# Context products of a pair of query blocks: two row groups of the bank, issued in turn, and a ScalarE copy for each block

**Trace summary.** How to read it: one execution, slowest core, us unless ns; L and a number is a source line. 1 busy time by engine, 2 the same in 40 slices (tenths; PEclk the granted TensorE clock), 3 DMA queues, 4 the chain that set the end, 5 groups by cost and what they waited for, 6 DMA issues and landing times. The chain is left out here.

```text
span 1143.2 us, 26300 instructions
## 1 busy us (share of the span) xinstructions
PE 1070.3 (94%) x8570; PEld 883.3 (77%) x8570; DVE 976.4 (85%) x1897; ACT 709.3 (62%) x1766; POOL 544.8 (48%) x952
## 2 busy tenths in 40 slices
PE   5899999999878989999999999998888999999998
PEld 4688888888655678788788878887866888888886
DVE  7699999999877887998989898764726999999997
ACT  5556666666555575756667666677746566666664
POOL 4232222222126776876667778879722322222221
PEclk9899999999977889999999999999959999999999
DMA  2467767776502101001110111110003777777773
GB/s 59 94 144 149 157 149 156 149 156 150 108 23 70 41 21 61 23 25 41 42 42 21 42 42 42 55 57 5 5 8 85 153 158 147 158 147 158 147 158 90
DMA packets 83016, 101.06 MB, mean 88 GB/s; under 512 B 57136, under 2 KB 70640, under 8 KB 74992
## 3 DMA queue, kind: packets, MB, share of 16 engines
q1 hardware_dynamic: 81872, 99.38, 39.0%
q10 hardware_dynamic: 1056, 0.52, 0.2%
HBM read 97.36 MB, written 2.51 MB: 87 GB/s over the span
## 5 line engine op out<-in xcount | busy, mean ns | idle before, releaser
L387 ACT ACTIVATE silu_f<-bank 128x512 f32<-128x512 f32 (+1 forms) x264 | 158.1, 599 | 164.1 <-PE bank L595 94.0
L264 POOL CAST whi<-raw 128x256 fp32r<-128x256 f32 (+1 forms) x128 | 65.2, 509 | 371.9 <-issue 215.7
L593 PE MATMUL bank<-xhi,whi 128*128 128x512 f32 x520 | 205.8, 396 | 6.2 <-DVE act_f L506 4.7
L521 DVE TENSOR_TENSOR act_f<-gated_f,mask_f 128x512 f32<-128x512 f32 x256 | 194.4, 759 | 19.8 <-DVE gated_f L509 5.9
L595 PE MATMUL bank<-xhi,wlo 128*128 128x512 f32 x520 | 204.6, 393 | 0.0
L594 PE MATMUL bank<-xlo,whi 128*128 128x512 f32 x520 | 204.5, 393 | 0.0
L397 ACT ACTIVATE ahi_f<-act_f 128x512 fp32r<-128x512 f32 (+1 forms) x264 | 166.9, 632 | 56.2 <-DVE act_f L521 41.1
L527 DVE TENSOR_TENSOR alo_f<-act_f,ahi_f 128x512 fp32r<-128x512 f32 (+1 forms) x264 | 184.3, 698 | 2.0 <-ACT ahi_f L397 1.6
L509 DVE TENSOR_TENSOR gated_f<-silu_f,bank 128x512 f32<-128x512 f32 x256 | 173.5, 678 | 8.7 <-PE bank L595 8.7
L1650 PE MATMUL bank<-ctab,hot 128*128 128x128 f16 x2048 | 129.1, 222 | 9.2 <-DVE G L1531 7.7
L1132 POOL TENSOR_TENSOR tmp<-G,trig 128x128 f32<-128x128 f32 x240 | 133.1, 584 | 4.1 <-DVE G L1531 3.8
(11 more groups left out here) (211 smaller groups left out, 1984.1 us busy)
## 6 DMA issues: line engine op xcount, KB each, us to landing
mask_f<-mask_dram_f SPq DMA_DIRECT2D x124, 512.0 KB, 6.2
idxb<-idx_dram SPq DMA_DIRECT2D x30, 512.0 KB, 3.7
raw<-n_ffn_expert_gate_k_dram SPq DMA_DIRECT2D x64, 64.0 KB, 5.8
raw<-in_ffn_expert_up_k_dram SPq DMA_DIRECT2D x64, 64.0 KB, 5.5
raw<-n_ffn_expert_down_k_dram SPq DMA_DIRECT2D x64, 64.0 KB, 5.2
cwin<-cpad SPq DMA_DIRECT2D x80, 16.0 KB, 2.1
mask_dram_f<-weightT_f SPq DMA_DIRECT2D x4, 256.0 KB, 3.0
out_dram<-xs SPq DMA_DIRECT2D x4, 256.0 KB, 2.7
```

The source lines that it names most:

```text
L387: act_e.activation(silu[m % 2][rows, :], gate_ps[m % 2][rows, :], ACT.Silu).then_inc(silu_done, 1)
L521: dve.tensor_tensor(act[m % 2][:, :], gated[m % 2][:, :], mask[slot][:, c * CHUNK:(c + 1) * CHUNK], ALU.mult).then_inc(masked_done, 1)
L593: pe.matmul(out, whi[slot][rows, i, :], hi[rows, :], start=first, stop=False)
```

**Old kernel.**

- time, median of 3 runs: 1144.37 us (1142.85 to 1144.41)
- profiled execution: 1144.97 us, span 1143.2 us
- granted TensorE clock, mean: 0.963
- TensorE (PE) busy: 1070.3 us, 94%
- weight load (PEld) busy: 883.3 us, 77%
- VectorE (DVE) busy: 976.4 us, 85%
- ScalarE (ACT) busy: 709.3 us, 62%
- GpSimd (POOL) busy: 544.8 us, 48%

**Reference program.**

```python
x = x + 0.5 * _L0_ffn_ref(_layernorm(x), ...)
x = x + _L0_attn_ref(_layernorm(x), ...)
x = x + 0.5 * _L0_ffn_ref(_layernorm(x), ...)

# _L0_attn_ref, per block of 128 queries
c_kv = x @ W_dkv                                   # 32 wide
I = jnp.where(local[None], jnp.inf, I)             # the 64 nearest keys are always taken
_, idx = jax.lax.top_k(I, kk)                      # kk = 96
key_c = (c_kv @ W_uk)[bi, idx].reshape(B_, L_, kk, N_HEAD, D_HEAD)
value = (c_kv @ W_uv)[bi, idx].reshape(B_, L_, kk, N_HEAD, D_HEAD)
...
scores = (jnp.einsum('bhld,bhlkd->bhlk', q_c, k_c) + jnp.einsum('bhld,blkd->bhlk', q_r, key_r)) * scale
attn = jax.nn.softmax(scores, axis=-1)
out = jnp.einsum('bhlk,bhlkd->bhld', attn, v)      # the kernel forms attn @ c_kv, 32 wide, and folds W_uv into W_out
out = out.transpose(0, 2, 1, 3).reshape(B_, L_, N_HEAD * D_HEAD)
return out @ W_out
```

**Change tried.** Of a pair, block 0 now goes to rows 0 to 31 of the bank and block 1 to rows 32 to 63, both in columns 0 to 127; before, both were in rows 0 to 31, in columns 0 to 127 and 128 to 255. The matmuls of the two blocks are issued in turn (near 0, near 1, far 0 of group 0, far 1 of group 0, ...), where before all five of block 0 came ahead of those of block 1. Number and size of the matmuls stay. As the blocks now lie on different partitions, ScalarE copies each out by itself: eight instructions of 32 x 32 elements a pair for four of 32 x 64.

```diff
--- before.py
+++ after.py
@@ -1252,10 +1252,12 @@
                 if i >= 1 and p == 0:
                     act.wait_ge(v_emptied, V_AT[("out", i - 1)] + 1)
                 key = ("ctx", i, p)
-                ctx = ring(key)[0:C, 0:256].rearrange("c (t q s) -> c q s t", q=HEADS // 2, s=2)
                 act.wait_ge(a_filled, A_AT[key] + 1)
-                for q in range(HEADS // 2):
-                    last = act.activation(CT[C * q:C * q + C, :, 32 * p:32 * p + 32], ctx[:, q, :, :], ACT.Copy)
+                for k in range(2):
+                    ctx = ring(key)[C * k:C * k + C, 0:128].rearrange("c (t q s) -> c q s t", q=HEADS // 2, s=2)
+                    at = BLK * (2 * p + k)
+                    for q in range(HEADS // 2):
+                        last = act.activation(CT[C * q:C * q + C, :, at:at + BLK], ctx[:, q, :, :], ACT.Copy)
                 last.then_inc(a_emptied, 1)
 
             def high_parts(n, p):
@@ -1683,19 +1685,15 @@
                     pe.wait_ge(win_loaded[i % 2], 80 * (i // 2 + 1))
                     if place(i)[1] == 0:
                         pe.wait_ge(head_loaded[place(i)[0]], 16)
+                far = p in far_pairs(i)
                 for k in range(2):
-                    blk_no = 2 * p + k
-                    part = slice(128 * k, 128 * k + 128)
-                    if p not in far_pairs(i):
-                        last = pe.matmul(o[0:C, part], chead[place(i)[0]][:, :], PT[u % 2][0:HEAD_KEYS, k, :],
-                                         start=True, stop=True)
-                        continue
-                    pe.matmul(o[0:C, part], cwin[i % 2][:, blk_no, :], PT[u % 2][0:WIN, k, :],
-                              start=True, stop=False)
-                    for g in range(4):
-                        last = pe.matmul(o[0:C, 128 * k + 32 * g:128 * k + 32 * g + 32],
-                                         G[i % 2][:, 4 * blk_no + g, 0:C], PT[u % 2][:, 2 + k, 32 * g:32 * g + 32],
-                                         start=False, stop=(g == 3))
+                    near = cwin[i % 2][:, 2 * p + k, :] if far else chead[place(i)[0]][:, :]
+                    last = pe.matmul(o[C * k:C * k + C, 0:128], near, PT[u % 2][0:WIN if far else HEAD_KEYS, k, :],
+                                     start=True, stop=not far)
+                for g in range(4 if far else 0):
+                    for k in range(2):
+                        last = pe.matmul(o[C * k:C * k + C, 32 * g:32 * g + 32], G[i % 2][:, 4 * (2 * p + k) + g, 0:C],
+                                         PT[u % 2][:, 2 + k, 32 * g:32 * g + 32], start=False, stop=(g == 3))
                 last.then_inc(a_filled, 1)
 
             def queries_turned(n):
```

**Effect.** The edit hardly moved the run time (+0.43%).

| | before | after |
|---|---|---|
| time, median of 8 runs each | 1144.41 us (1142.85 to 1147.35) | 1149.61 us (1145.70 to 1154.11) |
| ratio | | 1.0043, 95% interval 1.0022 to 1.0063 |
| span of the profiled execution | 1143.2 us | 1151.3 us |
| granted TensorE clock in it, mean | 0.963 | 0.955 |

The account below looks back on a forecast made before the run. The prediction took TensorE, though not alone, to limit the attention: about 7 us gained over fifteen tiles, less 2 to 3 in the last tiles, makes 4 to 5 us less, so 1140 us, range 1129 to 1150.

Parts of the forecast that it names:

- ten matmuls in 0.6 us, eight copies in 1.55: Context products of one pair: matmuls 0.6 us for 1.06, 0.45 saved; ScalarE copies 1.55 us for 0.88, 0.67 more.
- 0.45 us stays in each of the two turns that are not full of ScalarE work: Attention: the other two attends of a tile keep their whole TensorE saving, 0.9 us a tile.
- the two turns full of ScalarE work lose 0.2 us each: Turns copying the next query parts or holding index scores: 0.67 us of added copies less 0.45 saved.
- The forecast 0.4: Loss a tile in the two turns full of ScalarE work, set against 0.9 us gained in the others.
- a tile was to gain 0.5 us: Net of a tile's four turns in the attention: 0.9 us kept less 0.4 lost.
- the 7 us: Attention: total gain of about 7 us, from 0.5 us in each of fifteen tiles.
- the last tiles give back 2 to 3 us: End of the attention: tiles fuller on ScalarE return some 2 to 3 us of the gain.
- The way to the other side: ScalarE on the path in three of four turns, 0.67 us outweighing 0.45: about 1151 us; slower by over 0.2%: chance 0.28.

**Why the prediction was wrong.**

**The main cause.** The change pays for 0.46 us a pair on TensorE with 0.69 us a pair on ScalarE, and each engine bounds the attention for part of a tile. With the copies kept at four (the context of half the blocks left out) the kernel took 1131.35 us, 14.3 less than before; with eight copies and the old matmuls 1162.04, 16.4 more. The two add to +2.0 us (+1.5 by the ratios), near the 2 to 3 us that the changed kernel lost in four runs at a granted clock near that of before (0.962 to 0.965); in its first eight runs the four at 0.961 and 0.962 lost 1.3 to 3.9. The rest of the measured 5 us goes with stretches at half clock (1.2 of 2.4 GHz).

**Forecast: ten matmuls in 0.6 us, eight copies in 1.55.** Right: 0.60 and 1.57. The Trainium skill, "TensorE: Matmul & The Clock Gate", Part 3 on packing small matmuls, says that matmuls whose outputs lie in different groups of 32 PSUM partitions run concurrently; the trace agrees, with 512 columns in 0.60 us on two groups for 1.06 on one. The Trainium skill, "ScalarE: Activation LUTs", rules for kernel authors, has about 0.3 us and 0.83 ns an element for an instruction whose bias comes by a pointer. The copies here give no bias: one of 64 columns took 0.210 us and one of 32 took 0.185, so the slope (25 ns for 32 columns) agrees and the fixed part is some 0.16.

**Forecast: 0.45 us stays in each of the two turns that are not full of ScalarE work. This step failed.** Those are the turns that form pairs 0 and 3. With the new form for pair 0 alone the kernel took 1146.04 us beside 1145.69, though that form saves 14 x 0.47 = 6.6 us of TensorE time. TensorE was busy 57 of 60 us there and looked like the limit, but in many tiles the weights it turns next came ready at the very moment it got to them: in tile 7 the 0.47 us became a wait of 0.59 us for GpSimd's division, which comes behind other work of GpSimd without a gap. The turn kept its 0.45 us in tiles 4, 6 and 8, where there is no such wait. In the changed kernel pair 0 kept 0.28 us in tiles 5 to 8 and 0.21 in tiles 10 to 12. For pair 3 the tile's interval changed by +0.04 us in tiles 5 to 8 and by -0.28 in tiles 10 to 12. With four copies it was +0.14 and -0.47: so in tiles 5 to 8 VectorE, busy 53 to 55 of 60 us, already takes the saving (a wait of 0.55 us for its sum of gathered keys in tile 7), and in tiles 10 to 12 the longer copies take 0.19 us of it, as they alone cost 0.18 there. The forecast left out that the product with the output weights waits for ScalarE as well (0.81 us in tile 5, nothing before).

**Forecast: the two turns full of ScalarE work lose 0.2 us each.** They lost 0.73 together in tiles 5 to 8 (-0.47 and +1.20) and 0.04 in tiles 10 to 12. In tiles 5 to 8 ScalarE's chain starts from VectorE's reduction, so that the matmuls of pair 1 end sooner for nothing, and the chain holds two context copies with no gap: 2 x 0.69 more, less the 0.46 of pair 2's matmuls and the 0.25 us of idle time that ScalarE had. The forecast 0.4 was mis-sized because each turn's matmul saving was set against its copies, as if the matmuls came ahead of the copies on one path.

Together, a tile was to gain 0.5 us; it lost 0.50 in tiles 5 to 8 and gained 0.45 in tiles 10 to 12, where the agreement with the forecast is luck: the first two turns kept 0.49 us for 0.9, and the other two lost 0.04 for 0.4. That is why the 7 us came out as nothing: in a second profile of the changed kernel TensorE stands 1.0 us behind at tile 13.

**Forecast: the last tiles give back 2 to 3 us; nothing was said of the clock.** This was the second failed step. In the first profile of the changed kernel TensorE was 2.6 us behind at tile 13 and 7.1 at the end of the attention, with 0.78 of full clock from 780 to 850 us (0.83 before). In this stretch TensorE waits for ScalarE's copies:

```profile
784.87 0.39 PE L1667 MATMUL bank<-ident,P 128*80 128x128 f32 x2 [1.81 <-ACT CT L1260]
785.09 0.38 PE L1670 MATMUL bank<-ident,P 128*128 128x128 f32 x2
785.31 1.77 PE L1678 MATMUL bank<-ident,G 128*64 128x128 f32 x8
```

The eight transposes after the wait took 1.77 us, where at full clock they take 1.04. The price of one such fall can be read from tile 9, which both profiles of the changed kernel run with the same waits: from one `weights_turned` to the next 9.34 us with the fall and 8.11 without, 1.23 us. The two profiles also show what the last tiles cost without more time at half clock. The second has 0.83 from 780 to 850 us, as the kernel before, and there the same program went from 1.0 us behind at tile 13 to only 1.25 at the last `weights_turned`, and 1.84 at the last output product. So of the 4.5 us that the first profile lost on this way some 4 are not the longer ScalarE chain by itself: they came with the lower clock.

With three spare matmuls ahead of these waits the kernel took 1145.28 us (ratio 1.0006), and with the old form in tiles 12 to 15 it took 1146.75 (ratio 1.0001); the changed kernel has 1.0043 in its first eight runs and 1.0025 in ten more. So the loss hangs on the new form in the last tiles, and time goes with the clock. Why the changed kernel gets half clock more often is not settled: the longer waits for ScalarE were not moved apart from the shorter matmuls, and the kernel with four copies, which has the shorter matmuls alone, also showed 0.959 to 0.963.

**The way to the other side** that was named, ScalarE on the path in three of four turns and about 1151 us, came near the time (1149.6), but mostly by another road, so the match is in part luck: ScalarE decides in two turns, VectorE, GpSimd and, at the output product, ScalarE swallow most of the saving in the other two, and the rest goes with the clock.

**What to carry to other kernels.**

When a change frees time on the busiest engine, look in the timeline at how early each of its next inputs is ready: an input that comes just in time, with no wait in the profile, turns the saving into a wait. Here time added to an engine with 25% idle cost in full where its work of a turn stood without a gap, so read the added and the saved time from the gapless stretch, not turn against turn. Before splitting outputs over row groups of a bank, price the copies out: here they doubled and took all of the gain, while the same matmuls with four copies (which left half of the context out) were worth 1.3%.

**What the runs showed of the hardware that was not expected.**

- A ScalarE copy of 32 partitions costs nearly the same for half the columns: 0.210 us for 64, 0.185 for 32 (means over 256 and over some 500 copies).
- Where the clock falls to half is not fixed by the program: in tile 9 the same instructions with the same waits (1.28 and 0.47 us) ran once with a fall and once without. The transposes after it show the two levels, 1.94 us and 1.08 for the same eight records:

```profile
684.04 1.94 PE L1704 MATMUL bank<-ident,QN 128*96 128x128 f32 x8
```

```profile
683.13 1.08 PE L1704 MATMUL bank<-ident,QN 128*96 128x128 f32 x8
```

- The spread goes with such falls: ten runs of the changed kernel reached from 1144.8 us at a mean clock of 0.968 to 1152.0 at 0.961.
